# Score chunks spread evenly over the weight folds, values' projections set between folds

## What was changed

The values' projections, four in a row before, are now two ahead of expert 1's fold, one in it and one behind it. The 64 score chunks of the prologue, one to each of the first 64 fold pieces of experts 2 to 7 before, are now spread over all 96, two to three pieces, each behind its piece; the transposition of group 0's maxima still stands ahead of chunk 48. The order of the banks, of VectorE, ScalarE, GpSimd and of the queues is unchanged.

```diff
@@ -767,19 +767,25 @@
             pe.wait_ge(w_in, 16 * 8)
             pe.wait_ge(o_zero, 1)
             pieces = [(m, f) for m in range(KC) for f in range(FC)]
+            values = FIRST_PROJECT[TRANSPOSES + QK_USES:]
             for piece in pieces:
                 fold(0, *piece)
-            for n in FIRST_PROJECT[TRANSPOSES + QK_USES:]:
-                project(r, n)
-            for piece in pieces:
+            project(r, values[0])
+            project(r, values[1])
+            for n, piece in enumerate(pieces):
                 fold(1, *piece)
+                if n in (len(pieces) // 2, len(pieces) - 1):
+                    project(r, values[2 + n // (len(pieces) - 1)])
             pe.wait_ge(rows_ready, 1)
-            for i in range((E - 2) * len(pieces)):
-                if i == CHUNKS:
-                    transpose_maxima(r, 0)
-                if i < CHUNKS + EARLY:
-                    score_chunk(r, (G, i) if i < CHUNKS else (G + 1, i - CHUNKS))
-                fold(2 + i // len(pieces), *pieces[i % len(pieces)])
+            rest = (E - 2) * len(pieces)
+            chunk = 0
+            for n in range(rest):
+                fold(2 + n // len(pieces), *pieces[n % len(pieces)])
+                if chunk * rest < (CHUNKS + EARLY) * (n + 1):
+                    if chunk == CHUNKS:
+                        transpose_maxima(r, 0)
+                    score_chunk(r, (G, chunk) if chunk < CHUNKS else (G + 1, chunk - CHUNKS))
+                    chunk += 1
             pe.wait_ge(w12_read, E)
             pe.wait_ge(init, G + 2)
             pe.wait_ge(init16, 2)
```

## The computation

```python
B, T, D = (4, 1024, 256)        # 16 heads of 16, 8 experts, FF = 1024
h = _layernorm(x) * (1 + ca) + sa
# attention
q = rope(heads(h @ W_q.T + b_q)); k = rope(heads(h @ W_k.T + b_k)); v = heads(h @ W_v.T + b_v)
scores = jnp.einsum('bhtd,bhsd->bhts', q, k)
probs = softmax((scores + causal_mask) / sqrt(16))
x = x + ga * (einsum('bhts,bhsd->bhtd', probs, v) @ W_o.T + b_o)
# experts, of the second half
h = jnp.einsum('ecd,edf->ecf', disp, w1) + b1[:, None, :]
y = jnp.einsum('ecf,efd->ecd', h, w2) + b2[:, None, :]
```

## Baseline

| | |
|---|---|
| median of 3 runs | 1288.76 us (1286.76 to 1296.15) |
| the profiled execution: its own time | 1284.93 us |
| its span in the trace | 1283.1 us |
| granted TensorE clock, mean | 0.911 |
| busy share of the span: TensorE | 76% |
| VectorE | 60% |
| ScalarE | 44% |
| GpSimd | 26% |

### Profiler output for the unedited kernel

The page is one execution under the profiler, slowest core; times in us unless marked ns, Lnnn a source line. Parts: engine busy times, 40 slices in busy tenths (PEclk is TensorE's granted clock), DMA queues, the critical chain, the costliest instruction groups (busy, mean ns, idle before and its releaser), DMA issues. The chain is left out here.

```text
span 1283.1 us, 21371 instructions
## 1 busy us (share of the span) xinstructions
PE 981.0 (76%) x8174; PEld 575.3 (45%) x8174; DVE 773.7 (60%) x2243; ACT 564.3 (44%) x1016; POOL 335.8 (26%) x194
## 2 busy tenths in 40 slices
PE   5885999898898997998997999648998888405500
PEld 3553644444444444444444444425666666405500
DVE  3785375777756875767676883136666655501287
ACT  2300254664445662546653557326665555101122
POOL 4511016700136502147102100102000000077273
PEclk9997999999999999999999999978999998557855
DMA  9799650285610590700774200171003000354444
GB/s 314 191 293 241 100 96 1 76 119 57 121 34 2 135 114 16 140 2 33 143 76 72 51 3 2 50 212 33 17 18 148 2 1 2 60 118 143 154 122 117
DMA packets 93397, 116.24 MB, mean 91 GB/s; under 512 B 10670, under 2 KB 70903, under 8 KB 93168
## 3 DMA queue, kind: packets, MB, share of 16 engines
q1 hardware_dynamic: 83808, 102.50, 36.2%
q10 hardware_dynamic: 6416, 6.30, 1.7%
q0 software_dynamic: 3072, 6.07, 1.6%
HBM read 81.10 MB, written 35.68 MB: 91 GB/s over the span
## 5 line engine op out<-in xcount | busy, mean ns | idle before, releaser
L865 ACT ACTIVATE pt<-st_ps 128x1024 f32<-128x1024 f32 (+3 forms) x384 | 295.9, 810 | 210.1 <-PE st_ps L655 207.7
L1006 DVE CUSTOM_DVE_ANT_0 junk<-bank_ps,tri 128x128 bf16<-128x128 f32 (+3 forms) x512 | 244.9, 488 | 87.1 <-PE bank_ps L629 63.8
L629 PE MATMUL bank_ps<-ks,qs 96*128 96x512 bf16 (+3 forms) x619 | 200.4, 331 | 76.8 <-DVE mp L1010 29.3
L1010 DVE TENSOR_REDUCE mp<-bank_ps 128x1 f32<-128x512 f32 x256 | 176.9, 691 | 76.9 <-PE bank_ps L629 62.5
L655 PE MATMUL st_ps<-qs,ks 99*128 99x512 bf16 (+3 forms) x768 | 199.4, 326 | 0.9 <-ACT pt L865 0.7
L672 PE MATMUL o_ps<-pt,vp 128*17 128x256 f32 (+3 forms) x3072 | 182.4, 328 | 0.0
L629 PEld LDWEIGHTS bank_ps<-ks,qs 96*128 96x128 bf16 x619 | 59.6, 97 | 189.1 <-DVE mp L1010 73.6
L653 PE MATMUL st_ps<-after,ident 128*128 128x128 bf16 x512 | 102.3, 220 | 5.6 <-ACT pt L865 4.8
L490 POOL TENSOR_TENSOR xn<-xn,sw 128x512 f32<-128x512 f32 x16 | 20.3, 1267 | 306.6 <-DVEq L1052 306.6
L672 PEld LDWEIGHTS o_ps<-pt,vp 128*17 128x17 f32 x3072 | 68.3, 97 | 69.8 <-issue 33.1
L655 PEld LDWEIGHTS st_ps<-qs,ks 99*128 99x128 bf16 x768 | 74.0, 98 | 39.8 <-ACT pt L865 2.6
(11 more groups left out here) (222 smaller groups left out, 1678.2 us busy)
## 6 DMA issues: line engine op xcount, KB each, us to landing
qk_scratch<-part SPq DMA_DIRECT2D x16, 768.0 KB, 3.6
qs<-qk_scratch SPq DMA_DIRECT2D x96, 128.0 KB, 9.0
ks<-qk_scratch SPq DMA_DIRECT2D x96, 128.0 KB, 9.4
xn<-in_x SPq DMA_DIRECT2D x6, 1024.0 KB, 8.8
pt<-in_w_t SPq DMA_DIRECT2D x5, 1024.0 KB, 10.9
xb<-in_x SPq DMA_DIRECT2D x4, 1024.0 KB, 11.0
x<-xn SPq DMA_DIRECT2D x4, 1024.0 KB, 5.4
b_x<-x SPq DMA_DIRECT2D x32, 128.0 KB, 2.8
```

Source lines behind the costliest of these rows:

```text
L629: last = nc.tensor.matmul(bank, queries, ks[g][0:SROWS, j, k0:k0 + keys], start=True, stop=True)
L865: nc.scalar.activation(pt[:, s % PT_BUFS, 2 * h:2 * h + 2, off:HALF], st_ps[:, h, :, off:HALF], ACT.Exp, scale=DH ** -0.5).then_inc(exp_do ...
L1006: ins = nc.vector.tensor_tensor_reduce(out=junk[:, turn % 2, 0:keys], in0=bank_ps[:, turn % 2, 0:keys], in1=tri[:, HALF - keys:HALF], scal ...
L1010: ins = nc.vector.tensor_reduce(mp[:, row, 1:2], bank_ps[:, turn % 2, 0:keys], AX.X, ALU.max)
```

## Measured

New time over old: 0.9934, so faster.

The changed kernel took 1280.17 us (median of 10 runs, 1277.06 to 1283.55), the one before 1288.2 us beside it. The ratio is 0.9934, 95% interval 0.9911 to 0.9957: 0.7% faster. The traced span fell from 1283.1 to 1276.0 us, by 7.1 us. All of it lies in the prologue: the first score multiplication of the attention proper (line 653) starts at 143.43 us in place of 150.51, and from there to the end both traces take 1132.6 us (1276.0 − 143.43 and 1283.1 − 150.51).

What follows compares the result with a forecast made beforehand. TensorE was taken to bound the prologue, held up by data and VectorE: the 13.40 us wait nearly vanishes, 1 us is gained, about 7 us of new wait comes. Prologue end 146.5 instead of 150.5 us; predicted 1285.0 us, range 1280 to 1291.

Steps and rivals of the forecast that it cites:

- a new wait of about 7 us ahead of expert 7: Prologue, TensorE: expert 7's weights, queued behind the maxima's rows, land at 134 to 135 us; expert 6 ends near 127.5.
- I count a gain of 1 us: Projections moved into expert 1's folds: the 3.67 us bank wait goes, most returns as waiting for VectorE's first maximum; 1 us gained.
- The other side: Prologue: contention with group 2's operands and late weights of experts 4 to 6 push expert 7's weights to 143 us; kernel 1293 us.

## Afterwards

### Why the prediction was right about the cause and wrong about the size

The prologue is the stretch in which TensorE folds the eight experts' weights, 16 pieces each, before the first attention step. The forecast was 1285.0 us, 1280 to 1291, from 4 us less in the prologue. Measured were 1280.17 us, 8.0 below the kernel before, and 7.1 us less in the prologue. The direction and the mechanism held; the gain was undersized.

**The main cause.** Before the change TensorE waited 13.40 us ahead of expert 5 for the operands of head group 1, whose first score chunk stood there. In the two traces these operands land at the same time: their chunk starts at 121.97 us before and at 121.90 after. What changed is how much fold work is left behind that moment. Before it was 48 pieces (experts 5 to 7), after it is 23, because the first chunk of group 1 now stands in the middle of expert 6. The 25 pieces at 0.448 us each (16 in 7.17 us) and one bias product of 0.98 us make 12.2 us. Two things gave part of it back: new waits behind 121.9 us (2.70 us for expert 7's weights, 0.49 us for VectorE), and the slow clock after the 2.70 us wait. There five pieces and two chunks took 4.27 us (131.90 to 136.17) where they need about 2.5 at full clock (0.43 us a piece, and 0.22 and 0.11 us for chunks of 512 and 256 columns), so 1.8 us. 12.2 − 3.2 − 1.8 = 7.2, against 7.1 measured. The slow stretch right behind the operands' landing is left out of the sum, since both kernels have it at the same length: by the same count it costs 1.7 us before (121.97 to 125.55) and 1.7 after (121.90 to 125.06).

**Shown by runs.** With the score chunks spread alone, and the values' projections left in a row, the prologue ended 6.75 us earlier. With the kernel before changed only so that group 1's 16 chunks stand at expert 7's pieces, and group 0's left as dense as they were, it ended 6.7 us earlier (whole kernel 0.9939, 0.9913 to 0.9965, beside 0.9934 for the change). So it is the later place of group 1's chunks, not evenness, that pays. With 0.9 MB of other data taken out of the queue ahead of the operands, the kernel before started that chunk 3.42 us earlier and ended its prologue 2.60 us earlier: the DMA backlog set the pace. Both were traced once, and in one other trace, of the kernel before with the values' projections moved, these operands landed 1.4 us sooner for no known reason, so the 3.42 us are less sure than their sign. The Trainium skill, DMA: Bandwidth & Descriptors, section "Queues, rings and completion order", says that on each DMA engine a queue's descriptors are consumed in ring order. The traces agree as far as that less ahead of the operands brings them sooner, and that a load of expert 7's weights took 18.4 us when issued behind them and 7.8 us in nearly idle queues. They show something more that stays unexplained: with expert 7's weights issued right behind the operands, the operands themselves landed 1.7 us later.

**The step that was mis-sized: "a new wait of about 7 us ahead of expert 7".** It measured 2.70 us. The forecast had four terms for it. The maxima would be complete near 122 us: their transposition ran at 119.91 us. Expert 7's weights would be issued at about 126 us: the two loads were issued at 123.45 and 124.08. They would take 8 to 9 us: the second load took 7.8. And expert 6 would end near 127.5: it ended at 129.0, which shortened the wait but not the prologue. The largest miss is the first, 2 us on the time of the maxima, for which the forecast gives no working; the time of issue follows from it. So expert 7 began at 131.90 us in place of 134.5, which is 2.6 of the 3.1 us by which the prologue's end was missed; the other 0.5 us is expert 7 itself, 11.5 us in place of 12. That the wait comes from the queue's order was right: with these weights issued ahead of the maxima's rows it vanished, and the prologue ended 2.5 us earlier still, at 140.93 us.

**The step "I count a gain of 1 us" for the moved projections.** For the stretch that it speaks of, this was wrong in sign, without consequence. That most of the removed bank wait comes back as a wait for VectorE held: its first maximum ran at 71.81 us, 71.87 before. But the idle time came in one piece and the granted clock fell with it, which the count left out. With this half alone TensorE stood idle for 6.72 us behind expert 1, the granted clock from 60 to 80 us was 0.66 too, and expert 4 ended 2.1 us later. The whole kernel's ratio was 0.9981 (0.9953 to 1.0009), not distinguishable from none. That its prologue still ended 1.04 us early is no confirmation of the 1 us: the operands landed 1.4 us sooner in that trace, for a reason that stays open. The wait for the operands absorbed the 2.1 us that were lost ahead of it. Beside the spread of the chunks the moved projections changed the prologue's end by 0.33 us (143.43 against 143.76). Here are the stretches 60 to 80 us of the kernel before and of the changed one; the columns are the busy time of TensorE, its weight loads, VectorE, ScalarE and GpSimd, then the granted clock, the DMA share and GB/s.

```profile
60.00:80.00 20.00, 17.34 (x94) 12.75 (x94) 17.89 (x52) 1.92 (x3) 3.48 (x2) 0.99 0.96 234
```

```profile
60.00:80.00 20.00, 13.60 (x43) 9.01 (x42) 14.74 (x41) 1.76 (x3) 3.42 (x2) 0.66 0.94 233
```

The granted clock was 0.99 of full speed before and 0.66 after, so behind the waits of 4.06, 1.31 and 1.02 us TensorE stood at 1.2 GHz, the lower of its two levels, for about two thirds of this stretch. The Trainium skill, TensorE: Matmul & The Clock Gate, section "What's actually happening", says that "the default state is throttled, and activity releases the throttle"; the row agrees.

**The other side** that the forecast named, contention that delays expert 7's weights to 143 us, did not come in the changed kernel, but it is real. In the kernel before with group 1's chunks moved to expert 7's pieces, these weights were issued 11.7 us earlier than in the changed kernel, behind the operands, and took 18.4 us; TensorE waited 6.16 us for them.

**What stays open.** The whole kernel's ratio allows 5.5 to 11.5 us, and the 8.0 us between the medians need not all be prologue. The two traces differ only there, but that is partly luck: behind the prologue they took 1132.6 us both, and the six other traces, whose kernels don't differ there, 1133.5 to 1140.4 us. So the 7.1 us of the prologue come from the rows of one trace each, and the whole kernel's gain rests on the medians. Why the operands' landing moved by 1 to 2 us between traces is open too.

### What to carry to other kernels

When an engine waits long for a transfer and the transfer's end doesn't move, count the work left behind that moment: moving independent work ahead of the wait gains at most that work, less what the new order makes late. Look at once at what the moved wait was holding up in a queue: here the maxima's rows stood ahead of a 2 MB load, and their later issue cost a wait of 2.70 us that one exchanged line in the queue's order took away, for 2.5 us of gain. And look at what is hidden behind the wait: once the operands' wait was gone, VectorE's 3.4 us of statistics held TensorE up in its place. Time lost ahead of such a wait cost nothing here (2.1 us were absorbed); by the same argument work saved there would gain nothing, which no run here shows.

### What the runs showed of the hardware

The operands' loads are far slower than the weights', with the DMA engines fully busy in both. In the kernel before, 85 to 105 us is weights and x (1024 KB loads to 128 partitions), 105 to 118 us mostly operands (128 KB loads to 16 partitions, rows of 2 KB):

```profile
85.00:105.00 20.00, 17.10 (x88) 11.27 (x87) 15.68 (x56) 0.60 (x1) 5.73 (x3) 0.91 1.09 359
105.00:118.00 13.00, 3.57 (x29) 1.90 (x27) 7.39 (x28) 0.60 (x1) 0.00 (x0) 0.76 1.09 170
```

At the same DMA share of 1.09 the queues moved 359 and 170 GB/s. So 1.5 MB of operands hold up what is behind them for longer than their bytes say. Where expert 7's weights were issued behind them at 112.42 us (group 1's chunks at expert 7's pieces), the second load took 18.4 us, against 7.8 in nearly idle queues. Whether the few partitions, the row length or the source makes the operands slow is not shown.

The same idle time does not always cost the clock. Both the changed kernel and that with the spread alone waited 2.04 us for VectorE near 98 us; the next fold piece took 0.60 us in the first and 1.04 us in the second, and the granted clock from 99 to 103 us was 1.00 and 0.57. The second had also waited 1.86 us for weights before 92.59 us, which the first had not.
